# 1/sum of an attention softmax laid out by 32x32 turns and a trip through device memory, in place of four TensorE transposes

**Profiler page.** One profiled execution on the slowest core, in us unless ns is written; L12 is line 12 of the kernel. 1 busy time (PEld: TensorE's weight loads), 2 busy tenths in 40 slices (PEclk: granted clock), 3 DMA queues, 4 the chain that ended last, 5 costly groups with the idle time before them and its releaser, 6 DMA issues.

```text
span 219.9 us, 4225 instructions
## 1 busy us (share of the span) xinstructions
PE 204.2 (93%) x1314; PEld 152.4 (69%) x1314; DVE 157.2 (72%) x471; ACT 132.1 (60%) x373; POOL 52.9 (24%) x140
## 2 busy tenths in 40 slices
PE   7996999859899999999999999999999999999950
PEld 3674799648767686867777686867777686776730
DVE  5788669887994685857586775948576685857485
ACT  2632410527975776868676886777677776867400
POOL 6490002702310420141115113201411320101111
PEclk9999999988999999999999999999999999999995
DMA  5859300000628552981597197359618753300003
GB/s 147 211 132 354 140 1 0 0 0 4 141 50 203 163 118 52 209 232 35 113 250 172 26 203 219 79 109 260 141 22 188 222 118 68 75 3 1 1 7 92
DMA packets 22877, 25.07 MB, mean 114 GB/s; under 512 B 4926, under 2 KB 15303, under 8 KB 22855
## 3 DMA queue, kind: packets, MB, share of 16 engines
q1 hardware_dynamic: 22326, 24.54, 44.3%
q10 hardware_dynamic: 528, 0.26, 0.4%
HBM read 13.26 MB, written 0.52 MB: 63 GB/s over the span
## 4 chain that ended last, share of the span: by engine, by line
PE 83%; DVE 9%; issue 3%; ACT 2%; POOL 1%; POOLq 0%; DVEq 0%; ACTq 0%
PE bank L838 62%; PE bank L1020 16%; PE bank L1053 4%; DVE hidden L597 1%; POOL rstd L374 1%; PE bank L858 1%; ACT hidden L533 1%; DVE q_both L692 1%; DVE score L621 0%; ACT q_both L508 0%; POOLq L60 0%; DVE stats L664 0%; ACT q_one L510 0%; DVE x_sb L794 0%; PE bank L963 0%
## 5 line engine op out<-in xcount | busy, mean ns | idle before, releaser
L758 DVE CUSTOM_DVE_ANT_0 neg_s<-bank,bias_sb,neg_null_now 128x512 f32<-128x512 f32 (+3 forms) x128 | 65.8, 544 | 44.3 <-PE bank L838 44.1
L533 ACT ACTIVATE hidden<-neg_s,neg_max 128x512 f32<-128x512 f32 (+3 forms) x128 | 70.8, 555 | 23.7 <-DVE neg_max L758 23.7
L1020 PE MATMUL bank<-ident,hidden 128*128 128x128 f32 x320 | 48.7, 275 | 0.2 <-ACT hidden L533 0.2
L838 PE MATMUL bank<-k_hi,q_both 128*128 128x512 f32 (+3 forms) x128 | 45.7, 362 | 2.1 <-DVE k_lo L704 1.4
L838 PE MATMUL bank<-probsT,v_sb 128*64 128x512 f32 (+3 forms) x256 | 44.6, 451 | 0.0
L838 PEld LDWEIGHTS bank<-k_hi,q_both 128*128 128x128 f32 x128 | 24.5, 191 | 21.1 <-DVE neg_max L758 17.6
L1020 PEld LDWEIGHTS bank<-ident,hidden 128*128 128x128 f32 x320 | 36.5, 141 | 2.9 <-issue 0.4
L838 PE MATMUL bank<-k_lo,q_one 65*128 65x512 f32 (+3 forms) x128 | 38.1, 328 | 0.0
L254 ACT ACTIVATE probsT<-bank 128x512 f32<-128x512 f32 x40 | 23.7, 593 | 17.4 <-PE bank L1020 17.3
L256 DVE COPY probsT<-bank 128x512 f32<-128x512 f32 x40 | 27.4, 684 | 1.4 <-PE bank L1020 1.4
L838 PEld LDWEIGHTS bank<-k_lo,q_one 65*128 65x128 f32 x128 | 24.8, 194 | 1.0 <-issue 0.2
(11 more groups left out here) (150 smaller groups left out, 273.8 us busy)
## 6 DMA issues: line engine op xcount, KB each, us to landing
bias_sb<-fside_16xSxS_dram SPq DMA_DIRECT2D x8, 512.0 KB, 5.4
q_both<-q_hi SPq DMA_DIRECT2D x28, 128.0 KB, 2.4
q_both<-q_lo SPq DMA_DIRECT2D x28, 128.0 KB, 2.4
q_one<-q_hi SPq DMA_DIRECT2D x28, 128.0 KB, 2.4
bias_sb<-fside_16xSxS_dram SPq DMA_DIRECT2D x8, 384.0 KB, 4.5
bias_sb<-fside_16xSxS_dram SPq DMA_DIRECT2D x8, 256.0 KB, 3.9
bias_sb<-fside_16xSxS_dram SPq DMA_DIRECT2D x8, 128.0 KB, 2.6
wq_sb<-L_cond_Wq_dram SPq DMA_DIRECT2D x1, 512.0 KB, 3.8
```

Source lines behind the costliest of these rows:

```text
L533: nc.scalar.activation(probs[:, b, h, at_t[t]:at_t[t] + w], neg_s[:, (b + i) % 2, off:off + w], ACT.Exp, bias=neg_max[:, b, h * QT + t:h * ...
L758: nc.vector.tensor_tensor_reduce(out=neg_s[:, (b + i) % 2, off:off + w], in0=S_BANK[(b + i) % 2][:, off:off + w], in1=bias_sb[:, par, h, a ...
L838: return nc.tensor.matmul(o, a, b, start=start, stop=stop, skip_group_check=loose)
L1020: last = nc.tensor.transpose(T_BANK[(b + i) % 2][:, cols(c)], probs[:, b, h, at:at + P], ident[:])
```

**Timings so far.**

- median of 3 runs: 222.15 us (221.29 to 222.44)
- the profiled execution: time, span: 221.59 us, 219.9 us
- busy share of the span: PE, DVE, ACT, POOL: 93%, 72%, 60%, 24%
- 140 to 155 us: busy us of 15.00, PE, DVE, ACT, POOL: 15.00, 10.98, 10.86, 1.90
- each of the eight stretches of 15 us from 80 to 200 us: PE busy, granted clock: 15.00, 1.00
- chain that ended last, by engine: PE 83%, DVE 9%, issue 3%, ACT 2%
- DMA share of 16 engines, 140 to 155 us: 0.53

**Reference program.**

```python
q = (xn @ Wq).reshape(b, n, H, DH).transpose(0, 2, 1, 3) * scale
...
sim = jnp.einsum('bhid,bjd->bhij', q, k) + bias   # null column first
sim = jnp.where(causal_mask, neg, sim)
...
attn = jax.nn.softmax(sim, axis=-1)
out = jnp.einsum('bhij,bjd->bhid', attn, v)
out = out.transpose(0, 2, 1, 3).reshape(b, n, INNER) @ Wo
return layernorm(out, g_out)
```

**Modification.** The reciprocal is written into a zeroed [128, 32] tile. VectorE transposes that tile in 32x32 blocks (`inv_rows`). GpSimd stores it to device memory in such an order that a row of tokens is contiguous, waits for the store, and loads each head's 512 numbers back with two transfers, each repeated over 64 partitions. So it goes for all steps but the last one, which keeps the repeat, the four transposes and the copy. SyncE's load of the bias moves from the end of a pair to the middle of the next one, and GpSimd's causal mask on it from the start of a pair to behind the transfers of the first step.

```diff
-        inv_sum = sb("inv_sum", [P, B, R])
-        inv_rep = sb("inv_rep", [P, B, QT, 2 * D])
+        inv_sum = sb("inv_sum", [P, B, 32])
+        inv_rows = sb("inv_rows", [P, B, 32])
+        inv_rep = sb("inv_rep", [P, QT, 2 * D])
+        inv_dram = nc.dram_tensor("inv_dram", [B, 32, P // 32, 32], f32, kind="Internal").ap()
...
# SyncE, body of a pair
-                for b in range(B):
-                    copy_queries(p + 1, b)
-                if p + 2 < PAIRS:
-
-                    sp.wait_ge(neg_ok, NU * ordinal(p, B - 1) + NU)
-                    load_bias(p + 2, par)
+                copy_queries(p + 1, 0)
+                if p > 0:
+
+                    sp.wait_ge(neg_ok, NU * ordinal(p - 1, B - 1) + NU)
+                    load_bias(p + 1, 1 - par)
+                copy_queries(p + 1, 1)
...
# GpSimd
+            def inverse_out(p, b):
+
+                pool.wait_ge(inv_rows_ok, ordinal(p, b) + 1)
+                if p > 0:
+                    pool.wait_ge(inv_in[b], 32 * p)
+                pool.dma_start(inv_dram[b].rearrange("r a i -> a r i"), inv_rows[:, b, :]).then_inc(inv_out[b], 16)
+
+            def inverse_in(p, b):
+
+                pool.wait_ge(inv_out[b], 16 * p + 16)
+                if p > 0:
+                    pool.wait_ge(head_ok, ordinal(p - 1, b) + 1)
+                for h in range(2):
+                    pool.dma_start(inv_wide[h * D:(h + 1) * D, b, :],
+                                 inv_dram[b:b + 1, h * QT:(h + 1) * QT].rearrange("x t a i -> x (t a i)").broadcast_to([D, S])).then_inc(inv_in[b], 16)
...
-                if any_step(p, b, 2):
-                    pool.wait_ge(wide_ps, n - 1)
                 pool.wait_ge(inv_ok, n + 1)
-                pool.tensor_copy(inv_rep[:, b, :, :]...).then_inc(inv_rep_ok, 1)
+                if (p, b) == (PAIRS - 1, B - 1):
+                    pool.tensor_copy(inv_rep[:]...).then_inc(inv_rep_ok, 1)
...
-                if p + 1 < PAIRS:
-
-                    causal(1 - par, j + par)
...
                 for b in range(B):
                     inverses(p, b)
+                    by_dma = (p, b) != (PAIRS - 1, B - 1)
+                    if by_dma:
+                        inverse_out(p, b)
+                    if by_dma:
+                        inverse_in(p, b)
+                    if b == 0 and p + 1 < PAIRS:
+                        causal(1 - par, j + par)
...
# ScalarE: the copy X_BANK -> inv_wide only for the last step
-                        if two and i == 0:
-                            act.wait_ge(wide_ps, ordinal(*two) + 1)
+                        if two == (PAIRS - 1, B - 1) and i == 0:
+                            act.wait_ge(wide_ps, 1)
+                            act.wait_ge(head_ok, ordinal(*two) - 1)
                             nc.scalar.activation(inv_wide[:, two[1], :], X_BANK[:], ACT.Copy).then_inc(wide_ok, 1)
...
# VectorE
+            nc.vector.memset(inv_sum[:], 0.0).then_inc(inv_zero, 1)
...
-                nc.vector.reciprocal(inv_sum[:, b, :], full_sum[:, b, :]).then_inc(inv_ok, 1)
+                nc.vector.reciprocal(inv_sum[:, b, 0:R], full_sum[:, b, :]).then_inc(inv_ok, 1)
+                if (p, b) != (PAIRS - 1, B - 1):
+                    if p > 0:
+                        dve.wait_ge(inv_out[b], 16 * p)
+                    dve.wait_ge(inv_ok, ordinal(p, b) + 1)
+                    nc.vector.transpose(inv_rows[:, b, :], inv_sum[:, b, :]).then_inc(inv_rows_ok, 1)
...
# normalise
-                dve.wait_ge(wide_ok, ordinal(p, b) + 1)
+                if (p, b) == (PAIRS - 1, B - 1):
+                    dve.wait_ge(wide_ok, 1)
+                else:
+                    dve.wait_ge(inv_in[b], 32 * p + 32)
...
# TensorE, the queries of the next pair into X_BANK: no more wait for wide_ok
-                            if any_step(p, b, 2):
-                                pe.wait_ge(wide_ok, ordinal(p, b) - 1)
+                            if p > 0:
+                                pe.wait_ge(qlo_ok[1 - b], p + b)
+                            elif b == 1:
+                                pe.wait_ge(qlo_ok[0], 1)
...
-                        if i == 4 and one and not drain:
-                            inverse_wide(*one)
```

More of the change, by code:

```diff
@@ L185, in moe_then_attention_program @@
         inv_rep_ok, wo_sum_ok = sems("inv_rep_ok wo_sum_ok")
+        inv_out, inv_in = sems("inv_out inv_in", B)
+        inv_zero, inv_rows_ok = sems("inv_zero inv_rows_ok")
         bias_ok, null_now_ok = sems("bias_ok null_now_ok", 2)
@@ L430, in inverses @@
                 pool.tensor_tensor(full_sum[:, b, :], row_sum[:, b, :], null_exp[:, b, :], ALU.add).then_inc(sum_ok, 1)
-                if any_step(p, b, 2):
-                    pool.wait_ge(wide_ps, n - 1)
                 pool.wait_ge(inv_ok, n + 1)
-                pool.tensor_copy(inv_rep[:, b, :, :].rearrange("p t (h d) -> p h t d", h=2),
-                                 inv_sum[:, b, :].rearrange("p (h t) -> p h t", h=2).unsqueeze(3).broadcast_to([P, 2, QT, D])).then_inc(inv_rep_ok, 1)
+                if (p, b) == (PAIRS - 1, B - 1):
+                    pool.tensor_copy(inv_rep[:].rearrange("p t (h d) -> p h t d", h=2),
+                                     inv_sum[:, b, 0:R].rearrange("p (h t) -> p h t", h=2).unsqueeze(3).broadcast_to([P, 2, QT, D])).then_inc(inv_rep_ok, 1)
             def body(p, par, j):
@@ L764, in invert @@
                 dve.wait_ge(sum_ok, ordinal(p, b) + 1)
-                nc.vector.reciprocal(inv_sum[:, b, :], full_sum[:, b, :]).then_inc(inv_ok, 1)
+                if p == 0:
+                    dve.wait_ge(inv_zero, 1)
+                nc.vector.reciprocal(inv_sum[:, b, 0:R], full_sum[:, b, :]).then_inc(inv_ok, 1)
[4 more added lines that the diff above has]
+                    nc.vector.transpose(inv_rows[:, b, :], inv_sum[:, b, :]).then_inc(inv_rows_ok, 1)
             def normalise(p, b):
                 dve.wait_ge(pv_ps, len(PIECES) * ordinal(p, b) + len(PIECES))
-                dve.wait_ge(wide_ok, ordinal(p, b) + 1)
+                if (p, b) == (PAIRS - 1, B - 1):
+                    dve.wait_ge(wide_ok, 1)
+                else:
+                    dve.wait_ge(inv_in[b], 32 * p + 32)
                 nc.vector.tensor_tensor(headsT[:, half(b)], PV_BANK[:], inv_wide[:, b, :], ALU.mult).then_inc(head_ok, 1)
@@ L1040, in weigh_values, with inverse_wide @@
                 last.then_inc(pv_ps, 1)
[L1042 to L1051, removed]
+            def inverse_wide():
+                pe.wait_ge(inv_rep_ok, 1)
                 for t in range(QT):
-                    last = nc.tensor.transpose(X_BANK[:, cols(t)], inv_rep[:, b, t, :], ident[:])
+                    last = nc.tensor.transpose(X_BANK[:, cols(t)], inv_rep[:, t, :], ident[:])
                 last.then_inc(wide_ps, 1)
@@ L1096, in body @@
                         if drain and (b, i) == (0, 3):
-                            inverse_wide(*one)
+                            inverse_wide()
                         if i >= 3 and one:
```

**Forecast.** TensorE, busy 15.00 of every 15.00 us from 80 to 200 us, was taken to set the pace: 222.15 - 8.85 = 213.3, plus about a microsecond of waits, gives 214.3 us, range 212.4 to 222.0.

**After the run.** The edit cost 3.8% of the run time.

The changed kernel takes 231.03 us (median, 228.43 to 231.95) where the kernel before took 222.3 us in the same session: ratio 1.0376, 95% interval 1.0334 to 1.0418. It is slower by 8.7 us, outside the range forecast and on the other side. Times are medians of all runs of a kernel, while ratios and their intervals compare only the runs in the faster of two states that its executions fall into, so the two can differ by a little.

A forecast was written before the change was run, and what follows sets the result against it.

The forecast's parts named there:

- The sum of what is taken away (8.85 us): TensorE's chain: four transposes of 1/sum, 0.59 us each time, gone in 15 of 16 steps, 8.85 us saved.
- the trip's price (6.4 us against 7.9 us of room): Between reciprocal and multiply: store, load, second load's issue, turn and semaphores make 6.4 us, fitting some 7.9 us.
- its first term, the store: GpSimd's store of 1/sum to device memory, priced like the nearest rows, copies of 128 KB at 2.4 us.
- The bias just in time: Bias load moved to mid-pair needs 5.4 us, the causal mask behind it about 1.5; expected just in time.
- The rival: Store and load meet bias traffic once a pair, delaying VectorE 4.5 us in seven pairs: 244.8 us; slower 0.19.
- 0.19 for slower: Whole kernel: chance given to the change making it slower, against faster 0.72 and same 0.09.

**Why the prediction was wrong.**

The main cause: the changed kernel takes 231.03 us in place of 222.3 because each 1/sum now comes by a store and a load whose result was wanted sooner than it came. In six of the fifteen trips the store runs while the bias of the next pair is being loaded, and takes 4.1 to 6.3 us instead of 2.4. GpSimd waits for it in order, so the loads and the causal mask behind it are late, and VectorE stands 25.5 us for the mask and 4.5 us for the loads. TensorE, which had no gap between 80 and 200 us, has 8.6 us of them. Two runs show it from both sides. With the bias loads cut to an eighth of their bytes no store took over 2.7 us and the kernel took 217.43 us. With every byte and the late stores kept (up to 7.0 us), but the bias load back in its old place, the mask out of the wait's way, the reciprocal first and the multiply by 1/sum put some 5.7 us later, it took 217.22 us.

- **The sum of what is taken away (8.85 us) was too large.** The forecast took the transposes' 0.59 us in the chain fifteen times. With the store and the loads left out of the changed kernel, so that nothing waited for them, it took 216.89 us, 5.2 us less than the kernel before. A step went from 9.88 to 9.51 us: ten matmuls beside the transposes took 1.48 us with them and 1.68 us without. A row of a chain says what an instruction occupied, not what its neighbours do when it is gone. This alone would still have left the kernel faster.
- **The step that turned the sign: the trip's price (6.4 us against 7.9 us of room) failed in its first term, the store.** The forecast took a store and a load at the 2.4 us that a 128 KB copy took at the median. Where no bias load met it the store did take 2.4 us; the loads took 3.4 us at the median, and in such a step the trip, from the reciprocal's end to the landing of the loads, took 6.8 us: there the sum was right. But six first-step stores took 4.1 to 6.3 us, since the same change had moved the bias load there. With the move put back, the second step's stores met it instead, and the time was 231.1 us. From the end of a reciprocal to its multiply it became 10.8 us in a late step, 4.25 us of which VectorE stood for the mask.
- **"The bias just in time" nearly held for the bias and failed for the mask.** The kernel before with the two moves alone took 222.35 us, no different. With the moves kept and the trip left out, VectorE waited 10.1 us in all for the mask, and TensorE lost 1.0 us between 80 and 200 us. With the trip VectorE's wait is 25.5 us: GpSimd waits for the store ahead of the mask, a path that the forecast did not price.
- **The rival named the collision, but not the path, and overpriced it.** It let the store and the load each take 5.4 us and passed the whole delay to TensorE by way of the multiply: 244.8 us. The loads did not meet the bias traffic (2.7 to 4.1 us; 2.8 to 4.4 us with the bias loads cut to an eighth), and the waits cost 231.03 - 216.89 = some 14 us, not 31.5. It was right that the delay isn't made up, since on VectorE the next reciprocal stands behind the late multiply: with the bias load in its old place, putting the reciprocal first was worth 6 us (231.1 to 225.05). In the changed kernel the same edit gave under 1 us (230.18 us), since there the mask waits as well. The forecast itself saw that store and bias load can meet once in each pair; 0.19 for slower was too little for that.
- **What made the store late is the bias load's traffic, not GpSimd's queue.** Issued by ScalarE on a hardware queue, a store of 16 KB that met the bias load still came back after 6.3 us. Bytes and packets of the bias load were only cut together. The Trainium skill, "DMA: Bandwidth & Descriptors", section "Queues, rings and completion order", gives a mechanism: the semaphore write that ends a transfer lands only after the earlier writes of that DMA engine, across its queues. The late stores agree with it; no run here tells it from plain sharing of busy engines, so that stays open.

**What to carry to other kernels.**

A step that leaves the busiest engine for a chain of transfers is priced by the transfer that meets the most traffic, not by the median, and against the time until its result is used; look up on the timeline which large loads are in flight when it is issued. Ask what stands behind its wait on an engine that works in order: here two waits on one late store lay side by side, so that taking either away gained under 1 us, and both some 6 us. If bytes can't be moved out of the way, buy time: with the multiply put some 5.7 us later at the price of a 0.6 us copy on an engine with room, the same late transfers were hidden and the kernel reached 217.22 us, 1.8% (1.2 to 2.5%) under the kernel before.

**What the runs showed of the hardware.**

- A 16 KB store to device memory took 2.1 to 2.7 us with the bias loads cut to an eighth, and up to 7.0 us beside the whole 1.28 MB of them. Issued on ScalarE's hardware queue in place of GpSimd's software queue, it was late alike: 4.8 to 7.4 us from the issue of such a store to that of the loads (4.4 to 6.6 us).
- A load of 256 KB repeated over 128 partitions, written as one transfer whose slowest dimension is 2, took 9.4 us at the median, where two transfers of 128 KB, issued one right behind the other, took 3.4 to 3.9 us each.
- Four transposes that fill 0.59 us of a saturated TensorE's chain gave back 0.37 us a step when they were left out.
